# A graph layer and a mixture of experts on one core: a new order of the passage between the two stages

**Profiler page.** The page is one execution under the profiler, slowest core; times in us unless marked ns, Lnnn a source line. Parts: engine busy times, 40 slices in busy tenths (PEclk is TensorE's granted clock), DMA queues, the critical chain, the costliest instruction groups (busy, mean ns, idle before and its releaser), DMA issues.

```text
span 423.8 us, 11713 instructions
## 1 busy us (share of the span) xinstructions
PE 406.6 (96%) x3381; PEld 398.3 (94%) x3381; DVE 324.2 (76%) x870; ACT 252.9 (60%) x604; POOL 289.3 (68%) x316
## 2 busy tenths in 40 slices
PE   8899999999999999988989999999999999999990
PEld 5799999999999999978989999999999999999990
DVE  5859988888888888876867777777677877886660
ACT  4854444444445555345567877687677776776660
POOL 5545888888888888867437666666666656666562
PEclk9999999999999999998999999999999999999997
DMA  7625774444444441137346464463263524321110
GB/s 258 229 100 201 248 226 175 151 150 150 152 152 150 146 145 50 50 115 238 117 114 205 125 183 138 143 207 87 82 196 100 173 64 125 85 87 37 49 51 3
DMA packets 40486, 57.86 MB, mean 137 GB/s; under 512 B 4734, under 2 KB 29182, under 8 KB 40448
## 3 DMA queue, kind: packets, MB, share of 16 engines
q1 hardware_dynamic: 29536, 35.22, 26.7%
q0 software_dynamic: 6624, 16.92, 11.1%
q10 hardware_dynamic: 4288, 5.25, 4.1%
HBM read 38.07 MB, written 20.62 MB: 138 GB/s over the span
## 4 chain that ended last, share of the span: by engine, by line
PE 52%; POOL 23%; issue 14%; DMA 3%; DVE 2%; ACT 1%; POOLq 1%; SPq 1%; DVEq 0%; ACTq 0%
PE ao_ps L610 21%; PE pj_ps L599 11%; PE pi_ps L599 11%; POOL expert_rows L1222 10%; POOL x L1214 8%; PE zt_ps L589 3%; POOL rs L1197 3%; PE pi_ps L504 2%; DMA stage<-adj_t 2%; PE pj_ps L504 2%; PE ao_ps L525 2%; DMA out<-y,tok 1%; POOL x L1206 1%; POOL out L1175 1%; POOL ds L1202 1%
## 5 line engine op out<-in xcount | busy, mean ns | idle before, releaser
L1175 POOL DMA_INDIRECT out<-y,tok x72 | 75.0, 1042 | 66.8 <-DVE y L997 54.5
L1222 POOL DMA_INDIRECT expert_rows<-x,slot_i x64 | 68.6, 1073 | 18.4 <-issue 16.9
L980 DVE TENSOR_TENSOR hl_<-hr,hh 128x256 fp32r<-128x256 f32 x144 | 60.8, 426 | 21.6 <-ACT hh L768 16.7
L674 ACT ACTIVATE mj_h<-pj_ps,rs 128x264 fp32r<-128x264 f32 x64 | 30.7, 482 | 66.5 <-PE pj_ps L504 66.3
L765 ACT ACTIVATE hr<-pj_ps,b_t 128x256 f32<-128x256 f32 x72 | 34.3, 476 | 56.6 <-PE pj_ps L599 56.6
L525 PE MATMUL ao_ps<-mj_h,adj_h 128*128 128x264 f32 x256 | 64.9, 284 | 0.0
L525 PE MATMUL ao_ps<-mj_l,adj_h 128*128 128x264 f32 x256 | 64.9, 284 | 0.0
L1278 POOL TENSOR_TENSOR res<-rt,b_sb 128x512 f32<-128x512 f32 x33 | 42.8, 1298 | 15.4 <-DVE hl_ L980 9.0
L1214 POOL TENSOR_TENSOR x<-xin,mi 128x528 f32<-128x528 f32 x32 | 43.3, 1354 | 11.2 <-ACT xin L685 10.9
L525 PEld LDWEIGHTS ao_ps<-mj_h,adj_h 128*128 128x128 f32 x256 | 48.3, 189 | 0.0
L525 PEld LDWEIGHTS ao_ps<-mj_l,adj_h 128*128 128x128 f32 x256 | 48.2, 188 | 0.0
(11 more groups left out here) (186 smaller groups left out, 1345.6 us busy)
## 6 DMA issues: line engine op xcount, KB each, us to landing
rt<-expert_rows SPq DMA_DIRECT2D x38, 260.0 KB
xt<-x_t SPq DMA_DIRECT2D x16, 512.0 KB, 5.5
xin<-x SPq DMA_DIRECT2D x16, 512.0 KB, 4.1
stage<-L_ffn_W ACTq DMA_DIRECT2D x10, 512.0 KB, 4.5
stage<-L_ffn_W SPq DMA_DIRECT2D x6, 512.0 KB, 5.3
expert_rows<-filling SPq DMA_DIRECT2D x9, 260.0 KB, 2.8
out<-y,tok POOLq DMA_INDIRECT x72
stage<-adj_t SPq DMA_DIRECT2D x2, 512.0 KB, 7.8
```

Of the source, the lines that this page charges most:

```text
L980: dve.tensor_tensor(hl_[:, c, :], hr[:, c, :], hh[:, c, :].bitcast(F32), ALU.subtract).then_inc(s_hl, 1)
L1175: pool.indirect_dma_start(out=out_rows, out_offset=bass.IndirectOffsetOnAxis(ap=tokens.bitcast(U32), axis=0), in_=values, in_offset=None, ...
L1222: pool.indirect_dma_start(out=rows, out_offset=bass.IndirectOffsetOnAxis(ap=slot_i[b % 2][:, t:t + 1].bitcast(U32), axis=0), in_=x1[b % X1 ...
```

**Old kernel.**

| quantity | before |
| --- | --- |
| median of 3 runs | 427.07 us (425.05 to 428.22) |
| profiled execution, its own time | 425.57 us |
| its span in the trace | 423.8 us |
| mean granted TensorE clock | 0.986 |
| PE busy | 406.6 us (96%) |
| DVE busy | 324.2 us (76%) |
| ACT busy | 252.9 us (60%) |
| POOL busy | 289.3 us (68%) |
| chain that ended last: PE, POOL, issue | 52%, 23%, 14% |

**Task.**

```python
x = x + gnn(layernorm(x), adj, W, b)
x = x + ffn(layernorm(x), W1, b1, W2, b2, Wg, bg)

def gnn(x, adj, W, b):
    mi, mj = x @ W[:, :256].T, x @ W[:, 256:].T
    deg = adj.sum(axis=1)
    return deg[None, :, None] * (mi + b) + einsum('ij,bjo->bio', adj, mj)

def ffn(xf, W1, b1, W2, b2, Wg, bg):            # xf: 8192 tokens; 8 experts
    idx = argmax(xf @ Wg + bg, axis=-1)
    for e in range(8):
        y = relu(xf @ W1[e] + b1[e]) @ W2[e] + b2[e]
        out = where((idx == e)[:, None], y, out)
    return out
```

**Patch.** TensorE: the four blocks of the last aggregation run without a break; the transposition of tile 0 and the ranks of batch 14 come behind them. The ranks of batch 15, which stood inside the second layer of tile 0, come behind it. The totals come behind the first layer of tile 1. The transposition of tile 3 moves from the head of the expert loop into the second layer of tile 2.

VectorE: the sums and statistics of batch 15's first half come ahead of the choice for batch 14; the low part of tile 0 comes earlier; all hidden parts of tile 0 come ahead of the choice for batch 15; region ends and table come behind the low part of tile 2; the low part of tile 3 comes ahead of finishing tile 2. ScalarE normalises tile 1 ahead of the hidden layer of tile 0. GpSimd scatters one block of batch 13 ahead of an addition.

Tiles 0 and 2 have result and token buffers of their own (`y_even`, `tok_even`), and tile 0's store has a semaphore of its own. SyncE issues the fills of experts 0 and 1 together, and the loads of expert e wait for the fill of expert e + 1 as well.

```diff
--- before.py
+++ after.py
@@ -168,8 +168,10 @@
         hl_ = sb("hl_", [P, KH, TILE], F32R)
         res = sb("res", [P, TH, D])
         y = sb("y", [P, TH, D])
+        y_even = sb("y_even", [P, TH, D])
         tok_early = sb("tok_early", [P, TH], I32)
         tok = sb("tok", [P, TH], I32)
+        tok_even = sb("tok_even", [P, TH], I32)
         ew_h0 = sb("ew_h0", [P, W1N + W2N], F32R)
         ew_l0 = sb("ew_l0", [P, W1N + W2N], F32R)
 
@@ -266,6 +268,7 @@
         s_yp = sem("output_products")
         s_y = sem("y_written")
         s_out = sem("output_scattered")
+        s_out_first = sem("output_of_first_tile_scattered")
 
         s_passed = sem("waits_passed")
 
@@ -400,27 +403,29 @@
 
             sp.wait_ge(s_table, 1)
             fill_behind(0)
+            fill_behind(1)
             sp.wait_ge(s_table, TABLE)
             base = EARLY
             for e in range(E):
                 if e % WORD == 0:
                     counts = tiles_of(sp, e // WORD)
                 tiles = counts[e % WORD]
-                sp.wait_ge(s_fill, 16 * (e + 2))
+                sp.wait_ge(s_fill, 16 * (min(e + 1, E - 1) + 2))
                 for parity in range(2):
                     sp.wait_ge(s_sc[parity], 16 * NT * B // 2)
                 first_row = sp.value_load(table_i[0:1, 3, e:e + 1], min_val=0, max_val=(E - 1) * CAP + EARLY * TILE)
                 with sp.Fori(0, tiles) as n:
                     load_tile(base + n, sp.snap((first_row + n * TILE).with_bounds(min_val=0, max_val=E * CAP - TILE)))
-                if e < E - 1:
-                    fill_behind(e + 1)
+                if e < E - 2:
+                    fill_behind(e + 2)
                 base = behind(sp, base, tiles)
 
             for n in range(2):
                 load_tile(base + n, 0)
             sp.wait_ge(s_rt, 16 * (base + 3))
             hold(sp)
-            sp.wait_ge(s_out, 16 * TH * (base + 1))
+            sp.wait_ge(s_out_first, 16 * TH)
+            sp.wait_ge(s_out, 16 * TH * base)
             hold(sp)
 
 
@@ -554,31 +559,30 @@
                         if s < B:
                             proj_j(s, t)
                             proj_i(s, t)
-                        if t == 2 and 2 <= s < B or t == NT - 1 and s == B:
+                        if t == 2 and 2 <= s < B:
                             ranks(s - 2)
-                        if t == NT - 1 and s == B:
-                            transpose_rows(0)
-                        if s <= B:
-                            agg(s - 1, t, parts)
+                        agg(s - 1, t, parts)
+                transpose_rows(0)
+                ranks(B - 2)
                 pe.wait_ge(s_xg, NT * B)
                 pe.wait_ge(s_mjl, NT * B)
                 pe.wait_ge(s_ewl, QUARTERS)
                 first_layer(0, 0)
                 pe.wait_ge(s_x1, NT * B)
-                second_layer(0, 0, range(1))
+                second_layer(0, 0, range(KH - 1))
+                transpose_rows(1)
+                second_layer(0, 0, range(KH - 1, KH))
                 ranks(B - 1)
-                second_layer(0, 0, range(1, 2))
+                first_layer(1, 0)
                 pe.wait_ge(s_seen, 2 * B)
                 pe.wait_ge(s_slot, 2 * B - 1)
                 pe.matmul(total_ps, ones_b[:], seen[B % 2][:], start=True, stop=True).then_inc(s_total, 1)
-                second_layer(0, 0, range(2, KH - 1))
-                transpose_rows(1)
-                second_layer(0, 0, range(KH - 1, KH))
-                first_layer(1, 0)
                 transpose_rows(2)
                 second_layer(1, 0)
                 first_layer(2, 0)
-                second_layer(2, 0)
+                second_layer(2, 0, range(KH - 1))
+                transpose_rows(EARLY)
+                second_layer(2, 0, range(KH - 1, KH))
 
             def transpose_rows(g):
 
@@ -621,7 +625,6 @@
             def all_experts():
                 pe.wait_ge(s_table, TABLE)
                 counts = [tiles for n in range(E // WORD) for tiles in tiles_of(pe, n)]
-                transpose_rows(EARLY)
                 base = EARLY
                 for e in range(E):
                     pe.wait_ge(s_ewl, QUARTERS * e + QUARTERS // 2)
@@ -772,8 +775,8 @@
                 split_quarter(1, 1, k, None)
             normalise(0)
             copy_transposed(0)
+            normalise(1)
             hidden(0, 0)
-            normalise(1)
             copy_transposed(1)
             normalise(2)
             hidden(1, 0)
@@ -988,13 +991,14 @@
                 dve.wait_ge(s_tok, g + 1)
                 dve.tensor_copy(tok_early[:].unsqueeze(2), rt[:, g % RING, :, D:D + 1].bitcast(I32)).then_inc(s_free, 1)
 
-            def finish_tile(g):
-                dve.wait_ge(s_out, 16 * TH * (g + 1))
+            def finish_tile(g, stored, count, values=y, tokens=tok):
+
+                dve.wait_ge(stored, 16 * TH * count)
                 dve.wait_ge(s_free, 2 * (g + 1 + RING))
-                dve.tensor_copy(tok[:], tok_early[:]).then_inc(s_tok, 1)
+                dve.tensor_copy(tokens[:], tok_early[:]).then_inc(s_tok, 1)
                 for t in range(TH):
                     dve.wait_ge(s_yp, TH * g + t + 1)
-                    dve.tensor_tensor(y[:, t, :], y_ps[t], res[:, t, :], ALU.add).then_inc(s_y, 1)
+                    dve.tensor_tensor(values[:, t, :], y_ps[t], res[:, t, :], ALU.add).then_inc(s_y, 1)
 
             def take_early(g):
 
@@ -1075,45 +1079,43 @@
 
             dve.sem_inc(s_y, TH)
             add_x1(B - 1, 0)
+            add_x1(B - 1, 1)
+            statistics2(B - 1, 0)
             choose(B - 2)
             count_chosen(B - 2)
             shift2(B - 2)
-            add_x1(B - 1, 1)
-            statistics2(B - 1, 0)
+            low_transposed(0)
             add_x1(B - 1, 2)
             count_done(B - 2)
             find_slots(B - 2)
-            low_transposed(0)
             add_x1(B - 1, 3)
             statistics2(B - 1, 1)
             variance2(B - 1)
             add_done()
-            hidden_parts(0, range(1))
+            hidden_parts(0, range(KH))
             choose(B - 1)
             count_chosen(B - 1)
             shift2(B - 1)
-            hidden_parts(0, range(1, HALF_H))
+            low_transposed(1)
             find_slots(B - 1)
-            hidden_parts(0, range(HALF_H, KH))
-            region_ends()
-            low_transposed(1)
             dve.wait_ge(s_b2, 32)
             residual(0)
-            finish_tile(0)
-            make_table()
+            finish_tile(0, s_out, 1, y_even, tok_even)
             hidden_parts(1, range(KH))
             low_transposed(2)
+            region_ends()
+            make_table()
             residual(1)
-            dve.wait_ge(s_pi, NT * B)
-            split_quarter(1, 1, 0)
-            finish_tile(1)
+            finish_tile(1, s_out, 1)
             hidden_parts(2, range(KH))
             residual(2)
-            split_quarter(1, 1, 1)
-            finish_tile(2)
+            dve.wait_ge(s_pi, NT * B)
+            for k in range(HALF_H):
+                split_quarter(1, 1, k)
+            low_transposed(3)
+            finish_tile(2, s_out_first, 1, y_even, tok_even)
             for k in range(HALF_H, QUARTERS):
                 split_quarter(1, 1, k)
-            low_transposed(3)
             dve.wait_ge(s_table, TABLE)
             base = EARLY
             for e in range(E):
@@ -1129,7 +1131,7 @@
                     if splits:
                         with dve.If(n < QUARTERS):
                             split_quarter(e + 1, 1 - i, n)
-                    finish_tile(g)
+                    finish_tile(g, s_out, g)
                 if splits:
                     with dve.If(tiles < QUARTERS):
                         for k in range(1, QUARTERS):
@@ -1171,10 +1173,10 @@
             pool.wait_ge(s_const, CONSTS)
             pool.wait_ge(s_zero, 8)
 
-            def scatter_out(values, tokens):
+            def scatter_out(values, tokens, landed=s_out):
                 pool.indirect_dma_start(out=out_rows, out_offset=bass.IndirectOffsetOnAxis(ap=tokens.bitcast(U32), axis=0),
                                         in_=values, in_offset=None, bounds_check=T - 1,
-                                        oob_is_err=False).then_inc(s_out, 16)
+                                        oob_is_err=False).then_inc(landed, 16)
 
             pool.sem_inc(s_free, 2 * RING)
             pool.sem_inc(s_tok, 1)
@@ -1243,8 +1245,8 @@
                     scale1(s + 1)
 
 
+            scatter_rows(B - 3, range(1))
             add_mi(B - 1, 1)
-            scatter_rows(B - 3, range(1))
             scale2(B - 2)
             scatter_rows(B - 3, range(1, NT))
             scatter_rows(B - 2, range(1))
@@ -1253,15 +1255,18 @@
             scatter_rows(B - 1)
 
 
-            def store_tile(g):
+            def store_tile(g, values=y, tokens=tok, landed=s_out):
                 for t in range(TH):
```

(13 more changed lines are left out.)

**Effect.** Slower: a run takes 1.1% more time than it did.

The changed kernel takes 429.97 us (median of 16 runs, 429.22 to 433.49), the kernel before 425.98 us on the same chips (16 runs, 423.46 to 428.22). The ratio is 1.0112 with a 95% interval of 1.0088 to 1.0136: slower by 1.1%, with a median just above the range of the prediction. The ratio is taken over all runs in the fast state and not from the two medians, which differ by 0.9%.

What follows compares the result with a forecast made beforehand. TensorE was taken to bound the kernel where the change acts. Saving 5.1 us of waits and lower clock, less about 3.8 us given back waiting for tile 3, made a gain of about 1.3 us: 425.8 us, range 421.5 to 429.8.

Steps and rivals of the forecast that it cites:

- first step: Behind the passage, expert tiles follow each other at TensorE's pace, so a gain or loss there moves the end by as much.
- The waits that were to go: TensorE's passage waits: 1.4 us for batch 14's ranks, 1.3 for low and 0.7 for high parts of transposed tiles; most saved.
- 1.7 us of lower clock: In the passage, a mean granted clock of 0.83 in the ten microseconds from 196 costs 1.7 us, which could be saved.
- VectorE's waits for stores: Two result buffers remove short VectorE waits for stores, which were mostly off the path; no size given.
- The giving back: At tile 3, TensorE finishes nearly all of tile 2 by 208, then waits for rows, losing about 3.8 of 5.1 us.
- slow outcome: Longer tile 3 wait, clock falling behind it: 1.7 us clock, some 2.5 fills, about 430 us; slower by over 1%: 0.16.
- The step on the fills: Later region ends delay the two fills to about 202.8 and 203.6 us, so tile 3's load comes at 207.7, not 205.13.

**Why the prediction was wrong.**

The forecast was a gain of about 1.3 us, from 427.07 (three runs) to 425.8 us; the kernel took 429.97, against 425.98 for the kernel before in sixteen runs.

**Main cause: the two new buffers slow the matmuls of both expert layers.** The forecast's first step was that behind the passage the expert tiles follow each other at TensorE's pace, so that only what the passage gains or loses moves the end. The pace itself changed: 6.151 instead of 6.006 us a tile, over 31 tiles 4.5 us, of which 3.7 are left when a few longer tiles of the kernel before are counted (190.7 instead of 187.0 us). The buffers were costed only as two places to write results, with some short waits less. But they are allocated in front of the expert weights and move these by 2,080 bytes against the transposed tiles and hidden parts, with which they meet in each matmul. With the kernel before and the two buffers merely allocated it took 428.88 us against 425.69 (ratio 1.0076, 1.0043 to 1.0109), 3.2 us of the 4.0 that the change cost; with the whole change and the buffers allocated last, 426.46 us (ratio 1.0025, 0.9983 to 1.0067). One unused buffer of 32 bytes in front of the weights was enough (1.0087, 1.0048 to 1.0125); the same 32 bytes in front of both operands cost nothing (1.0005, 0.9975 to 1.0036).

The page "SBUF — State Buffer" of the Trainium skill, section "Operand start alignment", requires of an operand's start no more than a multiple of its element size, and says that this is about legality and not speed, and that its runs timed nothing. All layouts here meet that rule; in speed they differ by 2.4% of a tile.

**The waits that were to go went.** The forecast counted 3.4 us of waits for the choice and for the parts of transposed tiles, and 1.7 us of lower clock. In the trace after, 0.5 us of waits are left beside the one for tile 3, and the clock is 1.00 from 196 to 206 us. The 18th matmul in the second layer of tile 2 starts at 206.28 us, against 210.54 before: 4.3 us were gained up to there. One reading of the trace before was off: the forecast had VectorE's waits for stores mostly off the path, yet the chain into the loop ran through two of them (`out<-y,tok`, 3.02 us from 203.43 and 2.58 from 209.29) to the low part of tile 3, for which TensorE stood 0.8 us.

**The giving back was right in kind and too small.** The forecast had the load of tile 3 at 207.7 us and that of tile 4 at 213.2, which would give back 3.8 us. They came at 206.59 and 212.82, and TensorE stood for 4.4 us. Behind that wait it ran at the lower clock, which the forecast's sum put at nothing and kept for its slow outcome: tile 3's transposition, a quarter of a second layer and the first layer took 6.84 us (210.97 to 217.81), where the same pieces take 0.44 + 0.72 + 2.82 = 4.0 us in the loop. Not all of these 2.8 us were lost, for the rows of tile 4 were normalised only by 216.65 us (215.56 and 1.09 long); their transposition starts at 217.81, so an estimate of the loss is 1.2 us. So the passage, which was to end 1.3 us earlier, ended 0.6 us later.

**The step on the fills named the wrong holder for most of the wait.** The forecast put the wait down to the fills that leave late. In the new order with the weights in their old place, writing the region ends about 2 us earlier cut the wait from 3.8 to 3.3 us only: the last scattered rows of batch 15, landed at 203.92 us, then held the load. By the load's own time the fills cost at most 1.5 of the 4.4 us (206.59 after, 205.13 before). GpSimd's last scatter starts at 200.75 us before and at 200.77 after. The new order brings TensorE to tile 3 four microseconds earlier, but not the rows that it needs there, so this part of the gain could not come.

**The slow outcome was named with the right time and the wrong cause.** The forecast's way to 430 us was the new wait with a lower clock behind it. Both came about, yet with the weights in their old place the kernel that has both took 426.46 us, against 425.69 before. What they cost alone, if anything, is below what these runs can tell.

The page "TensorE: Matmul & The Clock Gate" of the Trainium skill, section "Part 1: The HAM clock gate", has a clock of two levels set by how busy TensorE has been. This trace agrees: 0.70 in the ten microseconds with the 4.4 us wait, 0.83 behind the shorter waits of the kernel before. It does not explain the slower loop, where the granted clock is 1.00 in both traces.

**What to carry to other kernels.**

A new buffer moves all that is allocated behind it. Where TensorE is the bound, allocate new buffers behind the operands of the matmuls, and after any change compare the length of one loop turn in both traces before reading waits: a small change of pace, times the number of turns, can outweigh the passage that the change was about. To part layout from order, allocate the buffer without using it. And before removing waits ahead of a stage, look up when its last input can come: here the last scatter of rows, which the change did not move.

**What was not expected of the hardware.**

The pace of TensorE's float32r matmuls of 256 columns in the expert loop depended on how the two operands in SBUF lie to each other, at a granted clock of 1.00 and with no wait in the trace: 12 of the first layer took 1.36 to 1.37 us in the layout of before and 1.41 to 1.43 us with the weights moved by 32 or 2,080 bytes against the tiles; 24 of the second took 2.83 and 2.87 to 2.88 us. The second layer kept to this in every tile without a stall. The first did not: with both operands moved by 32 bytes every other tile took 1.41 to 1.42 us for 12, and in the old layout a few tiles of either order took 1.41 us or more.

The transpositions kept their 0.44 us, and the graph stage its pace: from 100 to 140 us both traces show TensorE busy throughout with 338 matmuls, although its operands in the moved tensors moved as well. Its projections even went the other way: by the addresses in the built programs `gw_h` starts at a multiple of 64 bytes in both, and `xt_hi` 32 past one before and on one after, and the 12 of one block take 1.47 to 1.49 us in both. So that operands that lie alike are read faster is not shown for TensorE in general. Why the graph stage is spared, and by what mechanism the expert layers are slowed, these runs do not show.
